# Load order, half-width constants, multiply-add normalising and seven f32 convolution groups in a convolution-plus-MLP kernel on eight cores

## Chip, cores and metric

The kernel runs on the 8 cores of one Trainium2 chip. Each core works on one image of the batch and the cores share nothing. The metric is the device time in microseconds (us) of the slowest core, taken as the median of several executions.

## The reference

The input `x` has the shape (8, 256, 64, 64): image, channel, row, column. What is computed, cut to what matters:

```python
x = x + conv3x3_mean(ln_c(x))          # ln_c: over the 256 channels of a pixel, eps 1e-6; depthwise box filter of 1/9
t = tokens(x)                          # a token is one pixel with its 256 channels
n = ln_t(t)                            # eps 1e-5
a_lo, a_hi = argmax(n[16:32] > .5), argmax(n[32:48] > .5)  # likewise b_lo of 48:64, b_hi of 32:48
mark = n[0] > .5; add = mark & (n[1] > .5); sub = mark & ~(n[1] > .5) & (n[2] > .5)
y_add, y_sub = mlp(ge, Wa, ba), mlp(ge, Ws, bs)            # ge: 2 used positions x 80 features (nibbles, n[65], n[66]); 3 layers, relu between
y = where(add, y_add, where(sub, y_sub, ge))
n[64:80] += 2 * onehot(round(y[0, 50]));  n[72:88] += 2 * onehot(round(y[1, 50]));  n[80] += carry   # all three only where add or sub
out = t + n
```

## The kernel before

A pixel row and the parity of its column give one of 128 partitions; a slot is one pixel for every partition, with its 256 channels along the free axis. There are 32 slots. The image is held twice: `xin` (33 slots, shifted by one for half of the partitions) feeds the convolution, `x1` (32 slots) takes the sum. The convolution is then two matrix products per group of 2 slots: `xin` of slots k, k+1 and of k+1, k+2, each with a banded 128x128 matrix. Group g is slots 2g and 2g+1; there are 16.

The input is loaded in chunks. The chunks of `xin` (`A_CHUNKS`) are called A0 to A4 here: slots 0-4, 5-8, 9-16, 17-24, 25-32. Those of `x1` (`B_CHUNKS`) are B0 to B4: slots 0-5, 6-13, 14-21, 22-27, 28-31, which are groups 0-2, 3-6, 7-10, 11-13 and 14-15. Five engines run lists that are written out by hand, one call a line; each engine issues in that order and waits on semaphores. The order of the lists is what sets the order of the work. By their names in the code:

- SP issues every DMA from one queue: all loads first, then ten stores, each behind a wait (`store_upper`, `store_lower`).
- DVE (VectorE) computes statistics of the input (`x_statistics(a, j)`, two slots in one instruction, L428), then for a whole chunk a chain of six small instructions `in_variance`, `in_root_inverse`, `in_quotient`, `in_deviation`, `in_gain`, `in_shift` (L462 to L491; ACT supplies the square root, `in_root_of`, between them). It adds the convolution's result to `x1` (`add_convolution(g)`, L438), takes the statistics of the sum (`x1_statistics`, L443), and goes through a second such chain for a chunk of B (`out_variance` to `out_gain`, L497 to L530). `marks(b)` (L536), `ranks(b)` and `first_marks(b)` decode the nibbles.
- Normalising, `norm(j)` for one slot, is spread over ACT (L896), DVE and POOL (L262).
- Groups 0 to 8 (`F32_GROUPS` = 9) are convolved in f32 (L1081). For the others the normalised input is split into a high and a low f16 half: `high(i)` on ACT (L902) and `low(i)` on POOL or DVE (L276), and the group is four f16 products (L1086). `SPLITS` says which slots go together: 18-20, 21-24, 25-28, 29-32.
- POOL (GpSimd) builds the features of the MLP (`operators(b)`, L299 to L320, and `features(b)`, L332 to L342).
- PE (TensorE) transposes them (`features_in(b)`, L1102), ACT copies them out (`features_out`, L923), and PE and ACT go in turns through `layer1`, `hidden1`, `layer2`, `hidden2`, `layer2_rest`, `hidden2_rest` and `layer3`, for four quarters q of a chunk. `token_major`, `chosen`, `digits` and `result` bring the outcome back and add it.
- `scale_out(g)` (L912 on ACT, L285 on DVE and POOL) multiplies a group of `x1` by `gain` and adds `shift`.

PE starts with 40 products on zeros (L1061) that depend on no load. An accumulator bank of the convolution serves every other group, so `convolve(g)` waits for `add_convolution(g - 2)`. The identity for the transposes and the ranks come as f32 in `cst` and are copied to bf16 by ACT (`convert_constants`, L863 and L864). The weights of layer 1 are split in three parts by ACT and POOL in turns (`weights_first` on ACT, `weights_rest` on POOL, `weights_second` on ACT, `weights_last` on POOL, `weights_third` on ACT).

Of the kernel before, what the change touches and what calls it, by code (L numbers as in the profile page):

```python
# [36 lines left out]
F32_GROUPS = 9  # L37
SPLITS = ((18, 21), (21, 25), (25, 29), (29, 33))
# [35 lines left out]
K_ID = 0  # L74
K_RANK = K_ID + P
K_IOTA = K_RANK + 3 * NIB
# [45 lines left out]
def build(nc, xin_d, x_d, weights_d, cst_d, band_d, bandf_d, out_d):  # L122
    with ExitStack() as ctx:
# [14 lines left out]
        identb = sb("identb", [P, P], BF16)  # L138
        rankb = sb("rankb", [P, 3 * NIB], BF16)
# [63 lines left out]
        consts_ready = sem("consts_ready")  # L203
# [150 lines left out]
        def _(sp):  # L354
# [9 lines left out]
            awaited = list(range(N_OUT))  # L364
            for i, (lo, hi) in enumerate(LOADS):
                load_in(i)
                if i == 2:
                    sp.dma_start(bandf[:, :, :], bandf_d).then_inc(bandf_loaded, 16)
                    sp.dma_start(weights[:, :], weights_d).then_inc(w_loaded, 16)
                    sp.dma_start(cst[:, :], cst_d).then_inc(cst_loaded, 16)  # L370
                if i == 4:
                    sp.dma_start(band[:, :, :], band_d).then_inc(band_loaded, 16)
                while awaited and i >= 2 and B_CHUNKS[awaited[0]][1] <= lo:
                    load_out(awaited.pop(0))
            for b in awaited:
                load_out(b)
# [14 lines left out]

            store_upper(0)
            store_upper(3)
            store_upper(1)
            store_upper(2)
            store_lower(1)
            store_lower(2)
# [7 lines left out]
        def _(v):  # L405
# [134 lines left out]
            def ranks(b):  # L540
                lo, hi = B_CHUNKS[b]
                if b == 0:
                    v.wait_ge(consts_ready, 2)
# [75 lines left out]
            x_statistics(0, 3)  # L619
            x_statistics(1, 5)  # L620
            x_statistics(1, 7)
            in_root_inverse(0)
            in_variance(0)
            in_quotient(0)
            in_deviation(0)
            in_variance(1)
            in_gain(0)
            in_root_inverse(1)
            in_shift(0)
            in_quotient(1)  # L630
# [12 lines left out]
            in_variance(2)
            in_root_inverse(2)
            add_convolution(1)
            in_quotient(2)
            x1_statistics(0)
            in_deviation(2)
            x1_statistics(1)
            in_gain(2)  # L650
            add_convolution(2)
            in_shift(2)
            x_statistics(3, 23)
            x_statistics(3, 21)
            x1_statistics(2)
            x_statistics(3, 17)
            x_statistics(3, 19)
            add_convolution(3)
            out_root_inverse(0)
            out_variance(0)  # L660
            in_variance(3)
            in_root_inverse(3)
            out_quotient(0)
            in_quotient(3)
            out_deviation(0)
            in_deviation(3)
            out_threshold(0)
            in_gain(3)
            out_gain(0)
            in_shift(3)  # L670
            marks(0)
            add_convolution(4)
            x1_statistics(3)
            ranks(0)
# [382 lines left out]
        def _(pe):  # L1057
# [36 lines left out]
            def features_in(b):  # L1094
                lo, hi = B_CHUNKS[b]
                if b == 0:
                    pe.wait_ge(consts_ready, 1)
# [220 lines left out]
```

## Time and profile before

| | us |
|---|---|
| median of 3 runs | 84.08 (83.92 to 84.6) |
| the profiled execution's own time | 84.96 |
| its span on the slowest core (core 5) | 83.2 |
| spans of the eight cores | 81.9 to 83.2 |
| busy: PE, DVE, ACT, POOL | 69.0, 59.6, 57.3, 40.0 |

The span runs from the first to the last instruction of a core; 1.76 us of the profiled execution lie around it. All durations below are of that one execution, on core 5. A row of the timeline gives start, duration, engine, line, operation, output, inputs and count; in brackets stands how long the engine sat idle just before it and what released it. Where the count is above 1 the duration is that of the whole stretch.

### The profile page before, as it was taken

What the parts mean: (1) busy time and instruction counts of PE and PEld (TensorE: products, weight loads), DVE (VectorE), ACT (ScalarE), POOL (GpSimd) and SP (SyncE); (2) the same over time, 40 slices, a digit from 0 to 9 for tenths busy, and PEclk for the clock granted to TensorE, in tenths of its full rate; (3) what the DMA queues carried; (4) which work ended last, traced back from release to release, by engine and by line L of the source; (5) the groups of instructions that cost most, each with busy time, mean ns of one, the idle gap of its engine ahead of it and who ended that gap; (6) DMA issues with size and microseconds to landing.
All of it is one profiled execution on the core that took longest, in us unless ns stands there. A gap on an engine that the chain in (4) does not pass through costs nothing.

```text
span 83.2 us, 1332 instructions; the slowest of 8 cores (81.9 to 83.2 us)
## 1 busy us (share of the span) xinstructions
PE 69.0 (83%) x356; PEld 31.1 (37%) x356; DVE 59.6 (72%) x186; ACT 57.3 (69%) x121; POOL 40.0 (48%) x116
## 2 busy tenths in 40 slices
PE   4999972999948599969988899969999999999200
PEld 1344421344223043434345343336452553666100
DVE  1124991786996999999995799987899919610650
ACT  6000229340299699999997999969899986897300
POOL 7200000211000469964899436948817888538800
PEclk9999999659999999999999999999999999999975
DMA  1969999999999995000600000000000099998175
GB/s 12 255 105 279 315 309 310 333 347 309 327 335 358 304 277 222 30 12 0 189 0 0 0 0 4 0 0 0 8 0 0 4 271 282 288 283 260 59 227 167
DMA packets 10519, 13.47 MB, mean 162 GB/s; under 512 B 400, under 2 KB 8976, under 8 KB 9872
## 3 DMA queue, kind: packets, MB, share of 16 engines
q1 hardware_dynamic: 10512, 13.39, 54.0%
q8 instruction: 3, 0.05, 0.2%
q14 instruction: 4, 0.03, 0.1%
HBM read 9.19 MB, written 4.19 MB: 161 GB/s over the span
## 4 chain that ended last, share of the span: by engine, by line
PE 34%; DVE 21%; POOL 13%; DMA 11%; ACT 8%; issue 6%; SPq 3%; POOLq 0%; DVEq 0%
DMA consts<-cst 11%; PE ps L1128 10%; PE ps L1081 6%; ACT xin L896 5%; POOL feat L342 4%; DVE out_stat L443 4%; PE ps L1152 4%; PE ps L1147 3%; DVE x L438 3%; DVE in_stat L428 3%; PE ps L1137 3%; PE ps L1117 3%; PE ps L1086 2%; DVE g L536 2%; DVE nlo L276 1%
## 5 line engine op out<-in xcount | busy, mean ns | idle before, releaser
L1081 PE MATMUL ps<-xin,bandf 128*128 128x512 f32 x36 | 18.4, 656 | 4.6 <-ACT xin L896 3.6
L1128 PE MATMUL ps<-h,wsb 128*128 128x384 f32 (+2 forms) x40 | 17.2, 527 | 0.0
L428 DVE BATCH_NORM_STATS2 in_stat<-xin 128x6 f32<-128x512 f32 x17 | 11.1, 690 | 7.8 <-DMA xin<-xoff 7.7
L896 ACT ACTIVATE xin<-xin,norm_shift,norm_gain 128x256 f32<-128x256 f32 x25 | 13.2, 590 | 4.4 <-DVE norm_shift L491 4.4
L912 ACT ACTIVATE x<-x,shift,gain 128x256 f32<-128x256 f32 x24 | 13.0, 597 | 0.0
L1081 PEld LDWEIGHTS ps<-xin,bandf 128*128 128x128 f32 x36 | 7.0, 206 | 14.8 <-issue 11.9
L438 DVE TENSOR_TENSOR x<-ps,x 128x512 f32<-128x512 f32 x16 | 10.8, 676 | 2.4 <-PE ps L1086 1.3
L1061 PE MATMUL ps<-blank 128*128 128x512 bf16 x40 | 10.7, 436 | 1.2 <-DVE blank L412 1.2
L939 ACT ACTIVATE h<-ps 128x384 f32<-128x384 f32 (+2 forms) x20 | 10.3, 513 | 1.6 <-PE ps L1128 1.2
L443 DVE BATCH_NORM_STATS2 out_stat<-x 128x6 f32<-128x512 f32 x16 | 10.8, 690 | 0.0
L932 ACT ACTIVATE h<-ps 128x384 f32<-128x384 f32 (+2 forms) x20 | 9.3, 505 | 0.2
L299 POOL TENSOR_TENSOR ut<-x,out_stat 128x12 f32<-128x12 f32 (+2 forms) x5 | 1.5, 291 | 15.9 <-DVE shift L530 15.9
L885 ACT ACTIVATE in_root<-in_stat,eps 128x8 f32<-128x8 f32 (+2 forms) x5 | 1.5, 297 | 10.0 <-DVE in_stat L428 10.0
L1128 PEld LDWEIGHTS ps<-h,wsb 128*128 128x128 f32 x40 | 6.6, 190 | 4.4 <-issue 3.9
L1061 PEld LDWEIGHTS ps<-blank 128*128 128x128 bf16 x40 | 4.3, 109 | 7.1 <-issue 2.5
L558 DVE STREAM_TRANSPOSE yt<-ps 128x192 f32<-128x192 f32 (+2 forms) x5 | 1.9, 388 | 6.9 <-PE ps L1152 6.9
L342 POOL TENSOR_TENSOR feat<-val,msk 128x198 bf16<-128x198 bf16 (+2 forms) x10 | 6.3, 657 | 0.4
L774 POOL TENSOR_TENSOR w_rest<-wsb,w 128x256 f32<-128x256 f32 x1 | 0.7, 669 | 11.7 <-ACT w L869 11.7
L1117 PE MATMUL ps<-featT,w 128*128 128x192 bf16 (+2 forms) x40 | 5.7, 253 | 0.5 <-ACT featT L923 0.3
L1086 PE MATMUL ps<-nhi,band 128*128 128x512 f16 x14 | 5.3, 379 | 0.9 <-DVE x L438 0.9
L1117 PEld LDWEIGHTS ps<-featT,w 128*128 128x128 bf16 x40 | 3.2, 98 | 6.0 <-issue 2.2
L1086 PE MATMUL ps<-nlo,band 128*128 128x512 f16 x14 | 5.3, 379 | 0.0
(89 smaller groups left out, 110.2 us busy)
## 6 DMA issues: line engine op xcount, KB each, us to landing
xin<-xoff SPq DMA_DIRECT2D x3, 1024.0 KB, 14.8
x<-x SPq DMA_DIRECT2D x2, 1024.0 KB, 19.3
out<-x SPq DMA_DIRECT2D x4, 512.0 KB, 4.2
x<-x SPq DMA_DIRECT2D x2, 768.0 KB, 18.4
out<-x SPq DMA_DIRECT2D x4, 384.0 KB, 2.9
xin<-xoff SPq DMA_DIRECT2D x1, 512.0 KB, 7.2
x<-x SPq DMA_DIRECT2D x1, 512.0 KB, 24.0
out<-x SPq DMA_DIRECT2D x2, 256.0 KB, 2.4
```

What stands on the lines that cost most here:

```text
L342: ins = eng.tensor_tensor(by_part[:, :, 0:PARTS, m * NV:(m + 1) * NV], over(val[:, lo:hi, :].unsqueeze(2), shape), over(mask, shape), ALU. ...
L428: in_st.count(v.bn_stats(in_stat[:, j:j + 2, :].rearrange("p w n -> p (w n)"), xin[:, j:j + 2, :].rearrange("p w c -> p c w")))
L438: v.tensor_tensor(cols, ps[:, BANK_CONV + gr % 2, :].rearrange("p (w c) -> p w c", w=GROUP), cols, ALU.add).then_inc(x1_done, 1)
L443: out_st.count(v.bn_stats(out_stat[:, gr * GROUP:(gr + 1) * GROUP, :].rearrange("p w n -> p (w n)"), x1[:, gr * GROUP:(gr + 1) * GROUP, :] ...
L896: eng.activation(xin[:, j, :], xin[:, j, :], ACT.Identity, bias=norm_shift[:, j:j + 1], scale=norm_gain[:, j:j + 1]).then_inc(n_ready[piec ...
L912: ins = eng.activation(x1[:, k, :], x1[:, k, :], ACT.Identity, bias=shift[:, k:k + 1], scale=gain[:, k:k + 1])
L939: act.activation(h2[:, q, 0:width_of(b)], ps[:, BANK_L2 + q % 2, 0:width_of(b)], ACT.Relu).then_inc(h2_ready, 1)
L1061: pe.matmul(ps[:, BANK_Y, :], blank[:, 0:P], blank[:, :], start=True, stop=True)
L1081: ins = pe.matmul(bank, bandf[:, i, :], xin[:, k + i:k + i + GROUP, :], start=i == 0, stop=i == 1)
L1086: ins = pe.matmul(bank, band[:, i, :], src[:, k + i:k + i + GROUP, :], start=n == 0, stop=n == 3)
L1117: ins = pe.matmul(ps[:, BANK_L1 + q % 2, m * half:(m + 1) * half], w1[:, m, :], featT[:, at:at + half], start=True, stop=True)
L1128: pe.matmul(ps[:, BANK_L2 + q % 2, 0:width_of(b)], w2[:, 0:MAIN], h1[:, q, 0:width_of(b)], start=True, stop=True).then_inc(l2_done, 1)
```

## The change

- SP's loads are reordered. The filter matrices `bandf` go ahead of chunk A1, B0's part of `x1` ahead of A2, and the weights and constants behind A3.
- The identity and the ranks are sent ready-made in bf16 (`halves`, 45 KB of f32 words that are read as bf16), so ACT's two copies go; `cst` keeps 8 KB of its 96 KB.
- `norm` on DVE and POOL multiplies by `norm_gain` and adds `norm_shift`, where it subtracted the mean and multiplied by the gain; so it waits for `in_shift` and no longer for `in_gain`. ACT's `norm` is as it was.
- Seven groups are convolved in f32 and nine from f16 halves; there is one more split (slots 14-16), and the second covers 17-20.
- The lists of all engines are in another order, and some calls are on another engine. The square roots stay on ACT, and so do the relus.

```diff
-F32_GROUPS = 9
-SPLITS = ((18, 21), (21, 25), (25, 29), (29, 33))
+F32_GROUPS = 7
+SPLITS = ((14, 17), (17, 21), (21, 25), (25, 29), (29, 33))
...
-        identb = sb("identb", [P, P], BF16)
-        rankb = sb("rankb", [P, 3 * NIB], BF16)
+        halves = sb("halves", [P, (P + 3 * NIB) // 2], F32)
+        identb = halves[:, 0:P // 2].bitcast(BF16)
+        rankb = halves[:, P // 2:(P + 3 * NIB) // 2].bitcast(BF16)
...
-            eng.wait_ge(in_gain_ready, chunk_of(j) + 1)
-            eng.tensor_scalar(xin[:, j, :], xin[:, j, :], in_stat[:, j, 1:2], norm_gain[:, j:j + 1], ALU.subtract,
-                              ALU.mult).then_inc(n_ready[piece_of(j)], 1)
+            eng.wait_ge(norm_ready, chunk_of(j) + 1)
+            eng.tensor_scalar(xin[:, j, :], xin[:, j, :], norm_gain[:, j:j + 1], norm_shift[:, j:j + 1], ALU.mult,
+                              ALU.add).then_inc(n_ready[piece_of(j)], 1)
...
             weights_rest()
+            norm(pool, 16)
+            norm(pool, 12)
+            norm(pool, 11)
             weights_last()
...
-            scale_out(pool, 4)
-            norm(pool, 25)
-            norm(pool, 29)
+            low(pool, 4)
...
-            def convert_constants():
-                act.wait_ge(cst_loaded, 16)
-                act.activation(identb[:, :], cst[:, K_ID:K_ID + P], ACT.Copy).then_inc(consts_ready, 1)
-                act.activation(rankb[:, :], cst[:, K_RANK:K_RANK + 3 * NIB], ACT.Copy).then_inc(consts_ready, 1)
...
+def half_constants():
...
+    k = np.zeros((P, P + 3 * NIB), np.float32)
+    k[:, 0:P] = np.eye(P)
+    k[:, P:] = np.tile(NIB - np.arange(NIB), 3)
+    return np.ascontiguousarray((k.view(np.uint32) >> 16).astype(np.uint16)).view(np.float32)
```

The counts by engine: ACT keeps 25 `norm` and 12 groups of `scale_out`, has a fifth `high` and loses the two copies. DVE has 5 `norm` in place of 6 and 4 groups of `scale_out` in place of 3. POOL has 3 `norm` in place of 2, a third `low`, and no `scale_out` in place of one group. In B2 to B4, the last part of ACT's list, stand 7 groups of `scale_out` behind `hidden1(2, 0)` where 5 stood. SP's stores begin with B1's upper half, where they began with B0's.

The loads on SP's queue, before (`xin<-xoff` are the loads of A, `x<-x` those of B, and A0 comes in two parts, of 512 and 768 columns; `wsb` are the weights):

```order
L357 DMA xin<-xoff 128x512
L357 DMA xin<-xoff 128x768
L357 DMA xin<-xoff 128x1024
L368 DMA bandf<-bandsf 128x256
L369 DMA wsb<-w 128x740
L370 DMA consts<-cst 128x192
L357 DMA xin<-xoff 128x2048
L361 DMA x<-x 128x1536
L357 DMA xin<-xoff 128x2048
L372 DMA band<-bands 128x256
L361 DMA x<-x 128x2048
L357 DMA xin<-xoff 128x2048
```

and after:

```order
L356 DMA xin<-xoff 128x512
L356 DMA xin<-xoff 128x768
L365 DMA bandf<-bandsf 128x256
L356 DMA xin<-xoff 128x1024
L360 DMA x<-x 128x1536
L356 DMA xin<-xoff 128x2048 x2
L370 DMA wsb<-w 128x740
L360 DMA x<-x 128x2048
L372 DMA halves<-half_k 128x88
L373 DMA band<-bands 128x256
L356 DMA xin<-xoff 128x2048
```

So A2, the first load of 2048 columns, stands behind B0 and ahead of the weights and constants, and A3 follows it at once.

DVE at the second chain of B2, before (`out_sd`, `thr` and `rstd` are the chain's later steps, `g` is `marks(2)`, and `nlo` is `low(2)`):

```order
L497 TENSOR_SCALAR out_var<-out_stat 128x8
L503 RECIPROCAL out_quotient<-out_root 128x8
L510 TENSOR_TENSOR out_quotient<-out_quotient,out_var 128x8
L276 TENSOR_TENSOR nlo<-xin,nhi 128x1024
L515 TENSOR_TENSOR out_sd<-out_quotient,out_root 128x8
L522 SCALAR_TENSOR_TENSOR thr<-out_sd,out_stat 128x8
L524 RECIPROCAL rstd<-out_sd 128x8
L536 TENSOR_TENSOR g<-x,thr 128x512
```

and after (here `nlo` is `low(3)`; the two `x<-ps,x` are `add_convolution(11)` and `(12)`):

```order
L275 TENSOR_TENSOR nlo<-xin,nhi 128x1024
L439 TENSOR_TENSOR x<-ps,x 128x512
L444 BN_STATS out_stat<-x 128x6
L439 TENSOR_TENSOR x<-ps,x 128x512
L504 RECIPROCAL out_quotient<-out_root 128x8
L498 TENSOR_SCALAR out_var<-out_stat 128x8
L511 TENSOR_TENSOR out_quotient<-out_quotient,out_var 128x8
L516 TENSOR_TENSOR out_sd<-out_quotient,out_root 128x8
L523 SCALAR_TENSOR_TENSOR thr<-out_sd,out_stat 128x8
L525 RECIPROCAL rstd<-out_sd 128x8
L537 TENSOR_TENSOR g<-x,thr 128x512
```

Both `low` calls of DVE now stand ahead of this chain, and nothing stands inside it.

POOL between the features of B1 and those of B2, before (`feat` ends `features(1)`, `ut` begins `operators(2)`; `x` is `scale_out(4)`, `xin` is `norm` of slots 25 and 29):

```order
L342 TENSOR_TENSOR feat<-val,msk 128x8x3x11 x2
L285 TENSOR_SCALAR x<-x,gain,shift 128x256 x2
L262 TENSOR_SCALAR xin<-xin,in_stat,norm_gain 128x256 x2
L299 TENSOR_TENSOR ut<-x,out_stat 128x16
L302 TENSOR_TENSOR val<-ut,rstd 128x8x2
```

and after:

```order
L341 TENSOR_TENSOR feat<-val,msk 128x8x3x11 x2
L275 TENSOR_TENSOR nlo<-xin,nhi 128x1024
L298 TENSOR_TENSOR ut<-x,out_stat 128x16
L301 TENSOR_TENSOR val<-ut,rstd 128x8x2
L302 TENSOR_TENSOR u<-ut,rstd 128x16
```

In their place stands one `low` (slots 29-32); the normalising of slots 25 and 29 is on ACT.

## Rows read from the trace of the kernel before

**Rows 1.** The head of the profile's page.

```profile
span 83.2 us, 1332 instructions; the slowest of 8 cores (81.9 to 83.2 us)
```

**Rows 2.** DMA issues on the page: KB each, median us from issue to landing.

```profile
xin<-xoff SPq DMA_DIRECT2D x3, 1024.0 KB, 14.8
...
consts<-cst SPq DMA_DIRECT2D x1, 96.0 KB, 9.0
```

**Rows 3.** Timeline of SP, the issues of the constants and of A3.

```profile
3.04 0.43 SPq L370 DMA_DIRECT2D consts<-cst  x1
...
5.95 0.76 SPq L357 DMA_DIRECT2D xin<-xoff  x1
```

**Rows 4.** Timeline of DVE.

```profile
15.08 2.50 DVE L428 BATCH_NORM_STATS2 in_stat<-xin 128x6 f32<-128x512 f32 x4 [2.23 <-DMA xin<-xoff]
...
19.53 0.69 DVE L438 TENSOR_TENSOR x<-ps,x 128x512 f32<-128x512 f32 x1 [1.05 <-PE ps L1081]
...
27.11 0.17 DVE L475 TENSOR_TENSOR in_quotient<-in_quotient,in_var 128x8 f32<-128x8 f32 x1 [0.46 <-DVE out_quotient L510]
...
37.34 0.69 DVE L536 TENSOR_TENSOR g<-x,thr 128x512 bf16<-128x512 f32 x1
...
46.50 1.22 DVE L276 TENSOR_TENSOR nlo<-xin,nhi 128x1024 f16<-128x1024 f32 x1 [0.51 <-ACT nhi L902]
...
48.04 0.69 DVE L536 TENSOR_TENSOR g<-x,thr 128x512 bf16<-128x512 f32 x1
```

**Rows 5.** Timeline of PE.

```profile
1.18 10.69 PE L1061 MATMUL ps<-blank 128*128 128x512 bf16 x40 [1.18 <-DVE blank L412]
14.13 8.80 PE L1081 MATMUL ps<-xin,bandf 128*128 128x512 f32 x16 [2.26 <-ACT xin L896]
23.99 1.99 PE L1081 MATMUL ps<-xin,bandf 128*128 128x512 f32 x4 [1.06 <-ACT xin L896]
...
54.98 0.62 PE L1102 MATMUL ps<-identb,feat 128*128 128x128 bf16 x8 [0.67 <-POOL feat L342]
```

**Rows 6.** Windows: us, busy of PE, PEld, DVE, ACT, POOL, granted clock, DMA share, GB/s.

```profile
14.13:19.57 5.44, 5.44 (x9) 2.37 (x10) 3.41 (x8) 2.17 (x6) 1.34 (x2) 0.69 1.02 337
...
28.05:68.40 40.35, 36.69 (x212) 16.76 (x212) 35.83 (x104) 38.27 (x76) 29.08 (x86) 1.00 0.19 59
68.40:77.74 9.34, 9.03 (x82) 5.19 (x82) 3.95 (x13) 7.77 (x19) 6.16 (x19) 1.00 0.90 257
...
55.00:77.50 22.50, 22.43 (x178) 12.07 (x178) 14.27 (x52) 19.67 (x43) 14.59 (x53) 1.00 0.45 130
```

**Rows 7.** Timeline of POOL.

```profile
41.64 1.23 POOL L342 TENSOR_TENSOR feat<-val,msk 128x264 bf16<-128x264 bf16 x2
42.86 1.21 POOL L285 TENSOR_SCALAR x<-x,gain,shift 128x256 f32<-128x256 f32 x2
44.06 2.56 POOL L262 TENSOR_SCALAR xin<-xin,in_stat,norm_gain 128x256 f32<-128x256 f32 x2
...
52.63 2.29 POOL L342 TENSOR_TENSOR feat<-val,msk 128x264 bf16<-128x264 bf16 x2
```

**Rows 8.** Timeline of ACT.

```profile
22.35 2.57 ACT L896 ACTIVATE xin<-xin,norm_shift,norm_gain 128x256 f32<-128x256 f32 x5 [3.69 <-DVE norm_shift L491]
...
28.05 3.06 ACT L896 ACTIVATE xin<-xin,norm_shift,norm_gain 128x256 f32<-128x256 f32 x6 [0.69 <-DVE norm_shift L491]
31.20 0.84 ACT L902 ACTIVATE nhi<-xin 128x768 f16<-128x768 f32 x1
...
45.31 1.06 ACT L902 ACTIVATE nhi<-xin 128x1024 f16<-128x1024 f32 x1 [0.51 <-POOL xin L262]
...
55.63 1.02 ACT L923 ACTIVATE featT<-ps 128x1024 bf16<-128x1024 bf16 x1 [0.69 <-PE ps L1102]
...
76.66 1.08 ACT L912 ACTIVATE x<-x,shift,gain 128x256 f32<-128x256 f32 x2
```

**Rows 9.** The chain that ended last, in order of time: start, us, what.

```profile
55.59 1.73 PE ps L1086 x8
```

More of the change, by code:

```diff
@@ L72 @@
 MAGIC = 1.5 * 2.0 ** 23
[L74 to L76 removed]
+K_IOTA = 0
 K_N = K_IOTA + NIB
@@ L361, in load_out @@
                 sp.dma_start(x1[:, lo:hi, :], x_d[:, lo:hi, :]).then_inc(x1_loaded[b], 16)
[L364 to L375, printed above, removed]
+            load_in(0)
+            load_in(1)
+            sp.dma_start(bandf[:, :, :], bandf_d).then_inc(bandf_loaded, 16)
+            load_in(2)
+            load_out(0)
+            load_in(3)
+            load_in(4)
+            sp.dma_start(weights[:, :], weights_d).then_inc(w_loaded, 16)
+            load_out(1)
+            sp.dma_start(halves[:, :], halves_d).then_inc(halves_loaded, 16)
+            sp.dma_start(band[:, :, :], band_d).then_inc(band_loaded, 16)
+            load_in(5)
+            sp.dma_start(cst[:, :], cst_d).then_inc(cst_loaded, 16)
+            for b in range(2, N_OUT):
                 load_out(b)
@@ L669, in _ @@
-            out_gain(0)
+            out_variance(0)
+            out_root_inverse(0)
+            in_variance(3)
+            out_quotient(0)
+            in_root_inverse(3)
+            out_deviation(0)
+            in_quotient(3)
+            out_threshold(0)
+            in_deviation(3)
+            marks(0)
+            out_gain(0)
+            in_gain(3)
+            ranks(0)
+            add_convolution(3)
+            first_marks(0)
             in_shift(3)
-            marks(0)
             add_convolution(4)
-            x1_statistics(3)
@@ L727, in _ @@
             out_variance(3)
-            low(v, 3)
+            add_convolution(14)
             out_root_inverse(3)
+            token_major(0)
             out_quotient(3)
@@ L1185, in _ @@
             layer1(1, 2)
+            layer2(1, 0)
+            convolve(14)
+            layer2(1, 1)
             layer1(1, 3)
-            convolve(12)
-            layer2(1, 0)
-            convolve(13)
-            layer2(1, 1)
+            layer2(1, 2)
+            convolve(15)
+            features_in(2)
             layer2_rest(1)
-            layer2(1, 2)
             layer2(1, 3)
-            features_in(2)
-            convolve(14)
-            convolve(15)
             layer1(2, 0)
@@ L1215, in _ @@
             features_in(4)
+            layer2_rest(3)
             layer2(3, 2)
-            layer2_rest(3)
             layer2(3, 3)
@@ L1291 @@
     weights = lay_out_weights(*(np.asarray(a) for a in (L0_ffn_Wa, L0_ffn_ba, L0_ffn_Ws, L0_ffn_bs)))
-    cst, band = constants(), bands()
+    cst, halves, band = constants(), half_constants(), bands()
     nc = bacc.Bacc("TRN2", target_bir_lowering=False, num_devices=1)
@@ L1309 @@
         off[0:H, 0:SLOTS], off[H:P, 1:IN_SLOTS] = img[0:H], img[H:P]
-        ins.append({"xoff": off, "x": img, "w": weights, "cst": cst, "bands": band.astype(np.float16),
+        ins.append({"xoff": off, "x": img, "w": weights, "cst": cst, "half_k": halves, "bands": band.astype(np.float16),
                     "bandsf": band.astype(np.float32)})
```

258 lines of the change are left out of this document (124 added, 134 removed).

## The prediction

> **What bounds the kernel now.** I read the windows first, since the shares on the page average over stages. From 28.05 to 68.4 us ACT works 38.27 of 40.35 us, and in the last stretch to 77.74 it works 7.77 of 9.34 [rows 6]: it is the fullest engine of the middle. From 55 to 77.5 PE works 22.43 of 22.5 us [rows 6]. So two queues run almost without a gap, ACT's from 22.35 on and PE's from 55, and what can be gained lies in when they start, what stands in them and where they wait. Then I read who releases each late start. ACT begins at 22.35 after 3.69 us of waiting for the shift of chunk A2 [rows 8], whose load DVE awaited until 15.08 [rows 4]. PE's dense stretch begins at 54.98 with the transposes of B2, released by POOL's features [rows 5]. POOL had waited for `marks(2)`, which DVE reached only at 48.04 because `low(2)` stood inside its chain at 46.50, itself waiting for ACT's `high(2)` [rows 4], which waited for POOL's normalising [rows 8].
>
> **Loads.** One queue carries them all, so I read landing against the KB queued up to and with a transfer. The constants, 1,746 KB into the queue, were issued at 3.04 and took 9.0: 12.04 us. A3, at 4,562 KB, was issued at 5.95 and took 14.8: 20.75 us [rows 2, 3]. A2, at 2,770 KB, ended DVE's wait at 15.08 [rows 4]. That is some 316 KB/us between the last two. In the new order A2 stands at 3,072 KB: 16.0 us, 0.9 later. A3 stands at 4,096: 19.3, 1.4 earlier. The weights stand at 4,466: 20.4. The half-width constants and `band` stand at 5,598: 24.0. B0 lands near 12.9 and is then waiting for its adds. The later loads keep their place.
>
> **The first convolutions.** DVE now finishes A0's chain before it touches A1, and ACT normalises slots 1 and 2 at once. I put `convolve(0)` ready at 11.7, just before PE's 40 products on zeros end at 11.87 (1.18 + 10.69), so the gap of 2.26 us [rows 5] closes. Before, that gap was followed by a granted clock of 0.69 over 14.13 to 19.57 [rows 6], a mean of the levels 2.4 and 1.2 GHz: four groups took 8.80 against 4 x 1.99 = 7.96 us [rows 5]. DVE's wait of 1.05 for `convolve(1)` [rows 4] goes with it. What is late next is `convolve(3)`: its bank waits for `add_convolution(1)`, which DVE reaches only behind A2's statistics, near 20.0. With `convolve(2)` over at 17.7, PE stands idle nearly 3 us there, longer than the old gap, so I expect the low clock at groups 3 and 4. Their readers come late, at 26.5 and 27.6 on DVE. At half clock group 3 ends at 24.6 and group 4 between 26.6 and 28.6, so this costs 0 to 1.0; I take 0, since the low stretch before ended while PE was busy.
>
> **ACT's start.** A2's statistics run from 16.0 to 18.5 (2.5 us, rows 4). Behind them DVE has two more statistics (0.61 each), two adds (0.60), another statistic and six small steps (0.1 to 0.2 each): the shift is ready at 22.2. ACT meanwhile has the weights: landed at 20.4, a copy, POOL's subtraction and two more copies, until about 22.45. So ACT starts 0.1 later than at 22.35 [rows 8]. POOL takes three of A2's eight slots. POOL's old form, subtract and multiply, took 1.28 us a slot; multiply and add, on tiles of the same shape in `scale_out`, took 0.61 [rows 7]. I take 0.61 as the nearest row: done at 24.1, ahead of need. At 1.28 they end at 26.1, `weights_last` at 26.8, and ACT, which would want `weights_third` at 26.1, loses 0.7.
>
> **DVE up to B2.** `marks(1)` moves from 37.34 [rows 4] to 35.8: +0.9 for A2's landing, -0.6 since the add of group 0 falls in the wait before it, -0.6 since the add of group 7 now stands behind, +0.3 since A4's chain stands ahead, and -1.5 for the two waits of 1.05 and 0.46 [rows 4]. From there both `low` calls (1.2 each) and all adds to group 12 are in front of `marks(2)`, and its chain is unbroken: 46.5 against 48.04. POOL took 6.9 us from there to PE's start at 54.98. Of this, 1.06 us is `features(2)`'s last pair, 2.29 against 1.23 for the same pair at 41.64 [rows 7], stretched while DVE ran `low(3)`; another 0.4 is small waits. Without them the features are done near 52.0, and PE, in its queue, reaches `features_in(2)` at 52.5: -2.5.
>
> The Trainium skill, "SBUF — State Buffer", Who interferes with whom, says that a DVE instruction with two inputs in SBUF and a GpSimd instruction that reads SBUF exclude each other, the second one blocked until the first ends. The stretched pair bears it out. By that rule `low(2)`, now at 38.5, blocks POOL inside `operators(1)` for up to its 1.2 us. That would move `features(1)` from 41.2 to 42.4, and PE does not come to those transposes before 43.5, so the sum is the same by either.
>
> **PE's queue.** Behind `features_in(2)` PE had 22.5 us of work up to 77.5 [rows 6], with the convolutions of groups 14 and 15 in it, 1.73 [rows 9]. In the new list these stand ahead, and `layer2_rest(1)` and a `layer2` stand behind instead, about 1.0 + 0.85. So PE's work behind is +0.1, and if nothing else held it PE would end 2.4 us earlier. Two groups moved from f32 (1.99, rows 5) to f16 (0.87, rows 9) save PE 2.2 us, at a time when it waits for others: nothing.
>
> **ACT's sum.** This is the tighter one. At the first slot of A3 ACT stood at 28.05 [rows 8]; now it comes there at 28.1 (22.45, 5.05 of work, 0.6 of waiting for `operators(0)` before `scale_out(0)`). Left over from there is more: four more `norm` (0.5 each from 3.06 / 6), one `scale_out` less (1.0), and one `high` of 1.06 in place of 0.84 [rows 8]: +1.2. ACT worked 38.27 + 7.77 = 46.04 of the 49.69 us after 28.05; 3.65 were waits. The wait of 0.51 for POOL's normalising and of 0.69 for the features of B2 [rows 8] go: 2.45 stay, of which 1.57 stand behind 68.4 [rows 6], where PE was the slower. Since ACT now has two more `scale_out` groups in that part, some of these 1.57 are filled. ACT's last instruction, which ended at 76.66 + 1.08 = 77.74, so ends between 28.1 + 47.24 + 0.88 = 76.2 and 77.8: -1.5 to 0.
>
> **The sum.** PE by itself ends 2.4 earlier, ACT by itself 0 to 1.5 earlier. They wait for each other in turns, but ACT's last instruction is a `scale_out` whose store is not the last one, so PE's end may move a little more than ACT's. I take -1.6, next to ACT's good end, because PE is now ahead in the stretch where ACT waited. What follows PE's end (5.7 us to the span's end: the last transposition, the digits, the last store) is kept. The profiled execution would go from a span of 83.2 [rows 1] to 81.6 and from 84.96 to 83.4; the median stood 0.88 below that execution, so I forecast 84.08 - 1.6 = 82.5 us.
>
> **Rivals.**
>
> First, *ACT alone decides and its waits stay*: the two scale groups do not fill the tail, ACT ends at 77.8 and the time is as before, 84.0. For it: 38.27 of 40.35 busy leaves nearly nothing to remove, and 1.2 us of work are added behind 28.05. Against it: two named waits of 1.2 us go.
>
> Second, *PE decides*: ACT keeps up, and the end moves by 2.4 or, if PE also loses its short waits behind 68.4 (9.03 busy of 9.34, rows 6), by 2.7: 81.5. For it: everything that feeds PE (features of B2, B3, B4) is 2 us or more earlier. Against it: ACT's count.
>
> Third, slower: *PE stays at the low clock through groups 3 to 6*. At half clock a group takes 4.0 us; groups 3 to 6 then end at 24.6, 28.6, 32.6 and 36.6 instead of 31.0 for the last. The transposes of B0 stand behind group 6 on PE and come at 36.6, and ACT's `features_out(0)`, due at 32.2, holds everything behind it for some 5 us: 84.1 - 1.6 + 5 = 87.5. Decisive is whether the clock is back by group 5: through group 5 only, group 6 ends at 34.6, ACT loses 2.9, and the time is 85.4. Against it: in the one low stretch recorded PE worked on and the clock returned [rows 5, 6]. The Trainium skill, "TensorE: Matmul & The Clock Gate", Part 1, has activity release the throttle, which speaks against this rival too; that row bears it out.
>
> Fourth, *the reordering does not reach ACT*: if A3 lands as late as it did (20.75), the statistic of slots 23 and 24, which stands inside A2's chain, holds the shift back by 1.4, and of the 1.6 only 0.2 are left: 83.9.
>
> **How the numbers follow.** Forecast (between 81.9 and 83.2): 0.40. PE decides (under 81.9): 0.22. ACT decides or A3 late (83.2 to 84.9): 0.23. The low clock stays or the like (over 84.9): 0.15. A measurement of this kernel tells about 1% (0.84 us) from no change. Faster than 83.24 is the first two, 0.62; between 83.24 and 84.92, 0.23; slower, 0.15. The range leaves about 0.1 off at each end: 80.9, which takes in the second rival with half a microsecond more, to 85.0. The likeliest case's own range is 81.9 to 83.2.
>
> **What would show it.** Right: PE goes from the zeros to `convolve(0)` without a gap; the statistics of A2 begin near 16.0 and A3's first near 19.3; POOL's `norm` takes about 0.6; `marks(2)` begins near 46.5 and `features_in(2)` near 52.5; the pair of `features(2)` takes about 1.2; ACT is busy over 95% up to 70. Wrong: a wait of ACT above 1 us between 22 and 68, a low clock behind 27, or `features_in(2)` earlier by 2 us while the last `layer3` is not, which would say that ACT's count alone decides.

## The result and the profile after

| | us |
|---|---|
| the kernel before, median on the same chip | 84.34 |
| the changed kernel, median of 4 runs | 83.36 (83.16 to 84.7) |
| ratio, 95% interval | 0.9887 (0.9838 to 0.9936) |
| the changed kernel once more, on another chip | 84.25 against 84.89; 0.9892 (0.985 to 0.9933) |

The change makes the kernel about 1.1% faster, some 0.95 us where the forecast had 1.6. The first profiled execution of the changed kernel was a disturbed one (84.7), so the rows below are those of core 0, the slowest, in the profiled execution of the second measurement (84.28), and of the first only one core is shown, for a single point.

The head of its page, its granted clock by slices, and the chain that ended last by engine, to hold against [rows 1]:

```profile
span 82.5 us, 1335 instructions; the slowest of 8 cores (80.9 to 82.5 us)
...
PEclk9999999999758999999999999999999999999985
...
PE 42%; DVE 31%; DMA 16%; SPq 3%; issue 2%; DVEq 0%
```

That chain in order of time (start, us, what), five of its pieces:

```profile
3.05 13.47 DMA xin<-xoff
16.54 2.50 DVE in_stat L429 x4
...
40.25 0.61 DVE x L439
41.00 1.89 PE ps L1082 x8
...
75.16 0.69 PE ps L1148 x16
```

This is the shortest account of the kernel now: the landing of A2, then DVE alone to 40.9, then PE alone to 75.9. ACT, which the forecast called the tighter sum, is not in it. In the chain of before, 8% were ACT and 13% POOL.

DVE's timeline, the rows that answer to [rows 4] (statistics of A2, `marks(1)`, `low(3)`, `marks(2)`):

```profile
16.54 2.50 DVE L429 BATCH_NORM_STATS2 in_stat<-xin 128x6 f32<-128x512 f32 x4 [2.08 <-DMA xin<-xoff]
...
36.35 0.69 DVE L537 TENSOR_TENSOR g<-x,thr 128x512 bf16<-128x512 f32 x1
...
43.18 1.22 DVE L275 TENSOR_TENSOR nlo<-xin,nhi 128x1024 f16<-128x1024 f32 x1
...
47.08 0.69 DVE L537 TENSOR_TENSOR g<-x,thr 128x512 bf16<-128x512 f32 x1
```

PE's timeline, for [rows 5]: the zeros, groups 0 to 2, group 3, group 4, the first product of group 10, the transposes of B2:

```profile
1.18 10.56 PE L1057 MATMUL ps<-blank 128*128 128x512 bf16 x40 [1.18 <-DVE blank L413]
11.58 5.31 PE L1077 MATMUL ps<-xin,bandf 128*128 128x512 f32 x12
21.19 3.12 PE L1077 MATMUL ps<-xin,bandf 128*128 128x512 f32 x4 [4.30 <-DVE x L439]
24.61 2.29 PE L1077 MATMUL ps<-xin,bandf 128*128 128x512 f32 x4 [0.30 <-ACT xin L892]
...
41.00 0.38 PE L1082 MATMUL ps<-nhi,band 128*128 128x512 f16 x1 [0.21 <-DVE x L439]
...
52.98 0.62 PE L1098 MATMUL ps<-halves,feat 128*128 128x128 bf16 x8
```

The gap behind the zeros is gone, the gap ahead of group 3 is there, and group 3 then takes 3.12 us instead of 1.96. The last row carries no wait: PE comes to `features_in(2)` out of its own queue.

POOL for [rows 7] (its three slots of A2, and the last pair of `features(2)`), and ACT for [rows 8] (the weights, the first norm of A2, `scale_out(0)`, `features_out(2)`, its only wait of the middle, its last instruction):

```profile
22.57 1.63 POOL L261 TENSOR_SCALAR xin<-xin,norm_gain,norm_shift 128x256 f32<-128x256 f32 x3 [0.71 <-DVE norm_shift L492]
...
51.70 1.23 POOL L341 TENSOR_TENSOR feat<-val,msk 128x264 bf16<-128x264 bf16 x2
```

```profile
20.70 0.42 ACT L865 ACTIVATE w<-wsb 128x256 bf16<-128x256 f32 x1 [1.32 <-DMA wsb<-w]
...
22.78 1.09 ACT L892 ACTIVATE xin<-xin,norm_shift,norm_gain 128x256 f32<-128x256 f32 x2
...
27.93 1.09 ACT L908 ACTIVATE x<-x,shift,gain 128x256 f32<-128x256 f32 x2 [0.82 <-POOL u L302]
...
53.83 1.02 ACT L919 ACTIVATE featT<-ps 128x1024 bf16<-128x1024 bf16 x1
...
55.69 0.60 ACT L935 ACTIVATE h<-ps 128x512 f32<-128x512 f32 x1 [0.35 <-PE ps L1124]
...
75.00 1.08 ACT L908 ACTIVATE x<-x,shift,gain 128x256 f32<-128x256 f32 x2
```

Windows (us, then busy us of PE, PEld, DVE, ACT, POOL, granted clock, DMA share, GB/s), for [rows 6]: the first three groups, groups 3 and 4, A2 to `marks(1)`, and PE's full stretch:

```profile
11.58:16.89 5.31, 5.31 (x13) 2.09 (x11) 3.01 (x10) 0.25 (x1) 0.00 (x0) 1.00 0.99 323
21.19:28.04 6.85, 5.41 (x9) 1.71 (x9) 6.31 (x25) 5.15 (x12) 3.77 (x9) 0.75 1.00 324
...
16.54:36.35 19.81, 12.30 (x37) 4.84 (x37) 19.22 (x61) 14.18 (x30) 10.39 (x22) 0.91 0.76 252
...
41.00:75.85 34.85, 34.77 (x250) 18.20 (x250) 26.10 (x81) 33.93 (x73) 23.03 (x74) 1.00 0.33 95
```

PE has no gap from 41.0 on (34.77 of 34.85), 14 us earlier than in before. DVE works 19.22 of the 19.81 us from A2 to `marks(1)`. The clock fell, to 0.75 over 21.19 to 28.04, a mix of the levels 2.4 and 1.2 GHz.

One core hides how much cores differ, so here are stages as means over the eight cores of each profiled execution, read from the same rows of each core (A2 is the start of its statistics, the column to the last `layer3` stops where its products start, and the end is what passes from the last instruction of DVE to the end of the span):

| | A2 | A2 to marks(1) | marks(1) to last layer3 | end | span |
|---|---|---|---|---|---|
| before | 14.65 | 21.94 | 39.48 | 2.85 (2.82 to 2.90) | 82.44 |
| changed, first | 15.51 | 20.57 | 38.83 | 3.21 (2.83 to 3.71) | 81.66 |
| changed, second | 15.88 | 20.23 | 38.82 | 3.19 (2.82 to 3.81) | 81.65 |

The column from `marks(1)` to the last `layer3` is rigid: 39.47 to 39.49 over the cores of before, 38.80 to 38.86 over the sixteen of after. So the gain of 0.8 on the mean span is -1.4 to -1.7 in DVE's stage and -0.65 behind `marks(1)`, less 0.9 to 1.2 for the later landing of A2 and 0.35 for an end that has become longer and differs by 1 us between cores. In DVE's stage 0.5 to 0.6 of the gain is waiting (DVE idles 1.51 us there on average before, 1.05 and 0.87 after); the rest is less busy time, 19.5 and 19.4 us instead of 20.4.

### The profile page after: what moved, and what is told of

Same layout as the page of the kernel before. It is cut to its first block, busy times and chain, and to the rows that moved or that the text cites. A ratio compares the mean times of both kernels' runs of the same rounds, so it can differ in the third digit from the quotient of the medians.

```text
span 82.9 us, 1335 instructions; the slowest of 8 cores (80.5 to 82.9 us)
## 1 busy us (share of the span) xinstructions
PE 67.6 (82%) x356; PEld 31.3 (38%) x356; DVE 61.2 (74%) x187; ACT 57.3 (69%) x120; POOL 40.1 (48%) x116
## 4 chain that ended last, share of the span: by engine, by line
PE 50%; DMA 20%; DVE 12%; ACT 8%; SPq 4%; issue 2%; POOL 1%; DVEq 0%
DMA wsb<-w 20%; PE ps L1124 16%; PE ps L1077 7%; PE ps L1082 6%; PE ps L1148 5%; PE ps L1143 4%; PE ps L1133 4%; PE ps L1113 4%; ACT xin L892 3%; SPq L356 3%; PE ps L1098 2%; DVE x L439 2%; DVE nlo L275 1%; DVE g L537 1%; ACT featT L919 1%
## 5 line engine op out<-in xcount | busy, mean ns | idle before, releaser
L1077 PE MATMUL ps<-xin,bandf 128*128 128x512 f32 x28 | 15.9, 718 | 6.2 <-DVE x L439 3.6
L1077 PEld LDWEIGHTS ps<-xin,bandf 128*128 128x128 f32 x28 | 6.0, 223 | 15.6 <-issue 12.0
L1057 PE MATMUL ps<-blank 128*128 128x512 bf16 x40 | 10.7, 437 | 1.2 <-DVE blank L413 1.2
L1082 PE MATMUL ps<-nhi,band 128*128 128x512 f16 x18 | 6.8, 379 | 0.4 <-DVE x L439 0.4
L1082 PE MATMUL ps<-nlo,band 128*128 128x512 f16 x18 | 6.8, 379 | 0.0
L275 POOL TENSOR_TENSOR nlo<-xin,nhi 128x1024 f16<-128x1024 f32 (+1 forms) x3 | 6.0, 2005 | 1.2 <-ACT nhi L898 1.2
## 6 DMA issues: line engine op xcount, KB each, us to landing
x<-x SPq DMA_DIRECT2D x2, 1024.0 KB, 19.5
```

The source lines that it names most:

```text
L1057: pe.matmul(ps[:, BANK_Y, :], blank[:, 0:P], blank[:, :], start=True, stop=True)
L1077: ins = pe.matmul(bank, bandf[:, i, :], xin[:, k + i:k + i + GROUP, :], start=i == 0, stop=i == 1)
L1082: ins = pe.matmul(bank, band[:, i, :], src[:, k + i:k + i + GROUP, :], start=n == 0, stop=n == 3)
```

## Experiments

Ratios are to the kernel before on the same chip; the changed kernel itself stands at 0.989.

**PE's gaps filled.** The first suspicion was the clock.

```diff
+            def fill(n):
+                for _ in range(n):
+                    pe.matmul(ps[:, BANK_Y, :], blank[:, 0:P], blank[:, :], start=True, stop=True)
             convolve(2)
+            fill(12)
             convolve(3)
+            fill(5)
             convolve(4)
+            fill(5)
             convolve(5)
```

> The changed kernel with 22 extra products on zeros on PE: 12 before convolve(3), 5 before convolve(4), 5 before convolve(5), in the gaps of 3.0, 2.5 and 0.6 us that core 6 of the changed kernel shows there (0.21 us each at the high level). The output is the same. Theory 1 (part of the gain is lost because PE's gaps are followed by the low level of the clock, and the slowest core is the one where it hits groups 4 to 6): no group of the first seven takes over 2.1 us on any core, ACT's first features_out no longer waits 1.36 us, the spans of the eight cores close up to 80.0 to 80.8, and the time is 1.0 us under the changed kernel's (ratio to the kernel before 0.975 to 0.98 against its 0.989). Theory 2 (ACT's count alone decides the end, and the clock costs nothing that ACT does not wait for anyway): the same time as the changed kernel, 0.989 within 0.003. Theory 3 (the low level has nothing to do with PE's gaps): the low stretches are still there, at the same places.

Measured: 0.9873 (0.9837 to 0.9909). The granted clock is 0.975 to 0.988 on all cores and group 3 takes 1.95 us, so the low stretches do come from the gaps. But `marks(1)` to the last `layer3` is 38.81, as in the changed kernel, and A2 to `marks(1)` is 20.05, which lies among the 20.02 to 20.57 of the five executions here and below that have the same DVE list and loads and leave the gaps open. So the price of theory 1 is not there: what the low level costs on average can't be told from nothing. What changed was the end: 2.89 on average, at most 3.03. The spans run with the landing of A2 and the weights.

**Loads in the old order.**

```diff
             load_in(0)
             load_in(1)
-            sp.dma_start(bandf[:, :, :], bandf_d).then_inc(bandf_loaded, 16)
             load_in(2)
-            load_out(0)
+            sp.dma_start(bandf[:, :, :], bandf_d).then_inc(bandf_loaded, 16)
+            sp.dma_start(weights[:, :], weights_d).then_inc(w_loaded, 16)
+            sp.dma_start(halves[:, :], halves_d).then_inc(halves_loaded, 16)
+            sp.dma_start(cst[:, :], cst_d).then_inc(cst_loaded, 16)
             load_in(3)
+            load_out(0)
...
```

> The changed kernel with the loads back in the old order (filter matrices, weights and constants behind A1, B0 behind A2), all else as changed. By the reasoning of the forecast A2 lands about 1 us earlier (15.0), A3 about 1.3 later (20.6), and the statistic of slots 23 and 24, which stands inside A2's chain, holds the shift of A2 and with it ACT's start back to about 22.6, convolve(3) waits as long for its bank (to 21.3) and the time is 0.5 to 1.2 us above the changed kernel's. If ACT's start hangs on the weights' late landing instead (ACT awaited them until 20.62 on core 6 of the changed kernel, with the shift ready at 21.8 and its first norm at 22.70), the early weights give back what A3 takes, and the time is the changed kernel's within 0.3 us.

Measured: 1.0125 (1.009 to 1.016), 2 us slower than with the new order, and for neither reason given. DVE on core 0:

```profile
17.51 0.69 DVE L439 TENSOR_TENSOR x<-ps,x 128x512 f32<-128x512 f32 x1 [4.43 <-DMA x<-x]
18.12 2.49 DVE L429 BATCH_NORM_STATS2 in_stat<-xin 128x6 f32<-128x512 f32 x4
```

The new list has the add of group 0 ahead of A2's statistics, and with the old loads B0 lands behind A2: DVE stands 4.43 us waiting for B0 with A2's statistics queued behind it. A2's statistics begin at 18.02 on average instead of 15.88; the two later columns are 19.78 and 38.81. List and loads belong together, and the loads' share cannot be priced alone.

**The old form of norm.**

```diff
-            eng.tensor_scalar(xin[:, j, :], xin[:, j, :], norm_gain[:, j:j + 1], norm_shift[:, j:j + 1], ALU.mult,
-                              ALU.add).then_inc(n_ready[piece_of(j)], 1)
+            eng.tensor_scalar(xin[:, j, :], xin[:, j, :], in_stat[:, j, 1:2], norm_gain[:, j:j + 1], ALU.subtract,
+                              ALU.mult).then_inc(n_ready[piece_of(j)], 1)
```

> The changed kernel with norm on DVE and POOL as before in form: subtract the mean, multiply by the gain (it still waits for the shift, so nothing else moves). By the forecast POOL's three slots of A2 take 1.28 us each instead of 0.54, weights_last comes 2.2 us later, and ACT loses about 0.7 us waiting for it: 0.7 us above the changed kernel. If the form costs time only off the path: the same time within 0.3 us. DVE's norm is expected to take the same in both forms (0.35 us a slot).

Measured: 0.9997 (0.9973 to 1.0021), 0.9 us slower. POOL and DVE on core 0:

```profile
21.50 3.64 POOL L261 TENSOR_SCALAR xin<-xin,in_stat,norm_gain 128x256 f32<-128x256 f32 x3 [0.69 <-DVE norm_shift L492]
25.11 0.67 POOL L780 TENSOR_TENSOR w_last<-w_rest,w_second 128x256 f32<-128x256 f32 x1
```

```profile
25.11 0.69 DVE L476 TENSOR_TENSOR in_quotient<-in_quotient,in_var 128x8 f32<-128x8 f32 x1 [0.42 <-DVE out_sd L516]
```

The size of the form is as expected, 1.21 against 0.54 us a slot. The way is another: `weights_last`, 2 us later behind the three slots, falls on a step of DVE's chain that takes 0.17 otherwise, and that step ends with it (25.80 and 25.78). A2 to `marks(1)` grows by 0.45 to 20.67; the rest of the 0.9 is not in the chain.

**More work for ACT, and more for PE, in the full stretch.**

```diff
             hidden2_rest(0)
+            for i in range(2):
+                act.activation(spare[:, i, :], weights[:, G_W1:G_W1 + 2 * P], ACT.Copy)
             scale_out(act, 3)
```

> The changed kernel with two more copies on ACT (256 columns of 128 partitions each, 0.4 us apiece, into tiles that nobody reads) behind hidden2_rest of chunk 0, near 46 us. Theory 2 (ACT's count decides): the end moves by the whole 0.8 us. Theory 3 (PE's queue behind features_in(2) decides, ACT has slack of 0.3 to 1 us there): 0 to 0.3 us. A mix, in which the two queues wait for each other in turns: 0.4 to 0.6.

```diff
             layer2(2, 1)
+            pe.wait_ge(x1_done, 15)
+            for _ in range(4):
+                pe.matmul(ps[:, BANK_CONV, :], blank[:, 0:P], blank[:, :], start=True, stop=True)
             features_in(3)
```

> The changed kernel with four more products on zeros (0.86 us together) on PE in its full stretch, ahead of features_in(3), near 59 us, into a bank that nobody reads then. Theory 3 (PE's queue decides behind features_in(2)): the end moves by 0.86 us, ratio 0.999. Theory 2 (ACT alone): nothing, 0.989. A mix, as the run with 0.84 us more on ACT had it (0.995): 0.3 to 0.6 us, 0.993 to 0.996.

Measured: ACT 0.9951 (0.9924 to 0.9979), PE 0.9992 (0.9961 to 1.0022). The traces are clearer than the times: from `marks(1)` to the last `layer3` it is 39.04 with more ACT (+0.2 for some 0.7 us of copies), and 39.67 with more PE (+0.85 for 0.86). PE's queue decides there and ACT has slack. The time of the ACT run is 0.5 above the changed kernel, of which this chain holds 0.2; the intervals of the two overlap, and where the rest would be is not shown.

**ACT's start.** The spans of the first run followed the landing of the weights, 2.1 us ahead of ACT's first norm of A2. So the weights of layer 1 were sent apart and earlier, and then also the statistic that waits for A3 was taken out of A2's chain. The changed kernel ran beside them.

> The changed kernel itself, unaltered, on the same chip as the next three, to compare them with: 0.989 of the kernel before, within 0.005. Its cores are expected to differ by what the last runs showed: ACT's first norm of A2 stands 2.1 us behind the landing of the weights on the cores where that comes late, and the span is that start + 58.9 us where the clock stays high, and up to 1.4 us more where the low level hits groups 4 to 6.

```diff
-            load_in(4)
-            sp.dma_start(weights[:, :], weights_d).then_inc(w_loaded, 16)
+            sp.dma_start(weights[:, 0:G_W2], weights_d[:, 0:G_W2]).then_inc(w1_loaded, 16)
+            load_in(4)
+            sp.dma_start(weights[:, G_W2:G_N], weights_d[:, G_W2:G_N]).then_inc(w_loaded, 16)
```

> The changed kernel with the weights' load in two: the first 416 columns between A2 and A3, the others behind A3. Theory W (ACT's start on the slow cores hangs on the landing of the weights, 19.2 to 20.9 us, through three steps of ACT and POOL): the copies are done before the shift of A2 is ready, ACT's first norm of A2 waits for DVE's shift on every core (21.4 to 22.2), and the slowest core gains 0.4 to 0.8 us on the changed kernel. Theory S (the shift, held by the statistic of slots 23 and 24 from A3, is as late): A3 lands 0.6 us later, so the shift does too, and nothing is gained. Theory 1 (the clock sets the slowest core): nothing is gained either, the slowest core is still one with a clock under 0.96.

```diff
             in_root_inverse(2)
-            x_statistics(3, 23)
...
             x1_statistics(2)
+            x_statistics(3, 23)
```

> As the last, and the statistic of slots 23 and 24 on DVE stands behind x1_statistics(2) instead of inside A2's chain. The shift of A2 then waits for nothing of A3. Theory W and S together: the shift is ready 0.9 to 1.3 us earlier (20.3 to 20.9), convolve(3)'s bank is free 0.7 us earlier, ACT's first norm of A2 starts at 20.5 to 21.0 on all cores, and with 53.4 us from that start to ACT's end on every core the time is 1.0 to 1.5 us under the changed kernel's. If ACT then waits for the shift of A3 (27.1 on core 7, 0.8 ahead of its reader), 0.3 to 0.6 of it goes again. If PE or the clock decide: the changed kernel's time.

Measured: 0.9892 (0.985 to 0.9933) unaltered, 0.9905 (0.9873 to 0.9938) with the weights earlier, 0.9916 (0.9885 to 0.9948) with both. Theory W falls: with the weights earlier, A3 stands behind them, and the shift of A2 is ready at 22.47 on average instead of 21.99. In the last one ACT starts 0.65 earlier (21.82 against 22.47 on average), waits 0.76 more for a statistic, and comes to `scale_out(0)` no earlier, since that waits for POOL and POOL for DVE's `out_gain(0)`. A2 to `marks(1)` is 20.39 to 20.42 on all eight cores, and DVE idles for only 0.67 us of it: in this run DVE's own list sets the stage.

**All of these with the gaps filled** (10, 5 and 5 products).

> As the last, with the products on zeros as well (10 before convolve(3), 5 each before convolve(4) and (5)). If the low level costs the slowest core something beside the start of ACT: 0.3 to 0.8 us under the run without them, granted clock over 0.975 on all cores. If not: the same within 0.2 us.

Measured: 0.9861 (0.9829 to 0.9894), 0.5 us below the run without the products, at the edge of the intervals. The rigid stages are the same (20.39, 38.82); A2 began 0.33 earlier, and the end shrank from 3.30 to 2.86. So the products act on the end, at 79 us, not on the convolutions at 21.

**The code transfer.** The DMA lines of 77 to 83 us on core 0 of the changed kernel (GB/s in 40 slices; landing of the last stores), and the transfer of the instruction queue in 75.75 to 76.75:

```profile
GB/s 212 294 300 283 297 243 38 10 17 24 48 276 307 300 277 294 239 335 304 290 284 304 283 297 304 253 69 24 20 20 24 14 0 0 0 0 0 0 0 0
...
out<-x SPq DMA_DIRECT2D x1, 384.0 KB, 3.7
out<-x SPq DMA_DIRECT2D x1, 256.0 KB, 3.4
...
q8 instruction: 1, 0.02, 11.3%
```

The last store ends with nearly a microsecond at some 20 GB/s, a sixteenth of the rate, which reads as one DMA engine behind the other fifteen. From 75.8 us on, before that store is issued, one code packet held an engine for 11.3% of 16 engine-microseconds, 1.8 us. The next run has 22 more instructions of PE, ahead of everything, and leaves the gaps open.

```diff
-            for _ in range(WARM):
+            for _ in range(28):
+                pe.matmul(ps[:, BANK_Y, 0:64], blank[:, 0:P], blank[:, 0:64], start=True, stop=True)
+            for _ in range(WARM - 6):
                 pe.matmul(ps[:, BANK_Y, :], blank[:, 0:P], blank[:, :], start=True, stop=True)
```

> The changed kernel with 22 more instructions' worth of PE code ahead of everything: 28 tiny products on zeros (64 columns) and 34 large ones in place of 40 large ones; the gaps before convolve(3) to (5) stay, so the low level of the clock after them stays as well. It tells apart why the run with products in the gaps had a shorter end. In the changed kernel 2.8 to 3.8 us pass from DVE's last instruction to the end of the span (the last store), in the kernel before 2.8 to 2.9 and in the run with the products in the gaps 2.8 to 3.1; in both unaltered kernels a transfer of the instruction queue q8 falls between 74.8 and 77.5 us, in the run with the products at 70.0 to 71.0. Theory F (that code transfer holds one of the 16 DMA engines back and the last stores land behind it; only the number of PE's instructions moves it): it now comes near 70 to 71.5, the end takes 2.8 to 3.1 us on all cores though the granted clock is as in the changed kernel (0.94 to 0.99), and the time is 0.2 to 0.5 us below the changed kernel's: a ratio of 0.983 to 0.987 to the kernel before. Theory C (the longer end goes with the low clock): ends of up to 3.8 us remain, and the ratio is 0.989.

Measured: 0.9854 (0.9827 to 0.9881), with the clock at 0.936 to 0.963. The transfer starts at 70.4 to 71.9 us, the ends are 2.83 to 3.03, and the two stages ahead of them stand as they were (20.11, 38.82). Its slowest core, core 5, in the same stretch:

```profile
GB/s 0 0 34 270 300 294 287 283 232 48 0 41 259 307 294 287 290 297 246 273 311 307 283 283 297 290 243 62 0 0 0 0 0 0 0 0 0 0 0 0
...
out<-x SPq DMA_DIRECT2D x1, 384.0 KB, 2.8
out<-x SPq DMA_DIRECT2D x1, 256.0 KB, 2.4
```

No tail at a sixteenth, and the last store lands in 2.4 instead of 3.4 us. Theory C falls, and what theory F forecast came: in all five kernels with 20 or 22 more PE instructions the longest end is 2.92 to 3.03, in the seven profiled executions without them that have the new loads 3.35 to 3.81. The gain in time, 0.3 us, lies inside the intervals; the ends are the clearer sign.

The mechanism of theory F is not shown to the end, as the kernel before has the transfer at the same place. On its eight cores it starts at 75.2 to 77.6 us and holds an engine for 0.9 to 1.6 us, and yet no end there is over 2.90. Core 5 of before, 77 to 83 us:

```profile
q8 instruction: 1, 0.02, 1.0%
...
out<-x SPq DMA_DIRECT2D x2, 256.0 KB, 2.4
out<-x SPq DMA_DIRECT2D x1, 384.0 KB, 2.8
```

So a transfer among the last stores is not enough by itself. In the changed kernel it holds its engine for 0.9 to 2.4 us: on two cores of the second execution where it starts at 75.7 us it holds it 0.94 and 2.40, and the ends are 2.95 and 3.77. Why it holds its engine longer there, and whether that is all, stays open.

**Work taken from ACT.**

```diff
             low(pool, 4)
+            scale_out(pool, 3)
...
-            scale_out(act, 3)
```

(with the 22 products of the first run)

> The run with the products on zeros in PE's gaps (22, as in the first run), and scale_out of group 3 moved from ACT (1.08 us near 45.4) to POOL, behind low(4), where POOL waits 1.6 us. If ACT's count alone decides (53.4 us from its first norm of A2 to its end on every core, whatever the clock): ACT needs 52.4 us, and the time is 1.0 us below that run's: a ratio of 0.975. If PE is full by then too (it works without a gap from 44 us on): 0.3 to 0.6 below, 0.980 to 0.984. If POOL's features of B2 are pushed back (they come at 47.1 to 52.0): no gain or a loss.

Measured: 0.9832 (0.9801 to 0.9864), the fastest of the study, 0.4% under the run it builds on, which is inside the intervals. From `marks(1)` to the last `layer3` 38.75: 1.08 us less on ACT brings 0.07.

**Eight f32 groups** on top of that: `F32_GROUPS = 8`, slots 16 to 20 split in one piece, one `high` and one `low` fewer.

> The run with 22 products on zeros in PE's gaps and scale_out of group 3 on POOL, and with eight f32 groups in place of seven: slots 16 to 20 are split in one piece, so ACT has one conversion less (0.55 us net), POOL 1.1 us less of low, and PE no longer waits 1.2 us for the first low before group 7 (it takes 1.98 us in f32 instead of 0.87). The runs so far say that PE's queue, full from the bank of group 10 on (near 40.3), decides the end: 0.86 us more on PE there moved ACT's and PE's last instructions by 0.83, 0.84 more on ACT by 0.2, 1.08 less on ACT by 0.1. If so, only an earlier start of that full stretch counts: ACT comes to the hidden layers of chunk 0 some 0.5 earlier, PE's waits of 0.57 and 0.70 there shrink, and the time is 0.2 to 0.5 us below the run with POOL's scale_out (0.983): 0.977 to 0.981. If DVE, which works without a wait from 28 to 50, sets the bank of group 10: the same as that run within 0.2 us. If the larger low (2.7 us on POOL) comes late for group 8: up to 0.4 us slower.

Measured: 0.9968 (0.9932 to 1.0003), slower. PE did lose the wait of 1.2 us, but DVE and POOL on core 0 show:

```profile
34.35 0.79 DVE L498 TENSOR_SCALAR out_var<-out_stat 128x8 f32<-128x8 f32 x1
```

```profile
32.49 2.62 POOL L275 TENSOR_TENSOR nlo<-xin,nhi 128x1280 f16<-128x1280 f32 x1 [1.84 <-ACT nhi L898]
```

DVE's step takes 0.79 instead of 0.26 and ends with POOL's `low` (35.14 and 35.11). A2 to `marks(1)` is 20.83 instead of 20.11, and PE's end follows it: 38.74 behind `marks(1)` again, and the mean span is 0.67 longer (81.76 against 81.09). So what lengthens DVE's stage comes back nearly in full in the span. The Trainium skill, "SBUF — State Buffer", Who interferes with whom, has a `tensor_scalar` of DVE in a 2-port mode, as well as a DVE instruction with two SBUF inputs, share a port pair with GpSimd that whoever issues first holds for a whole instruction. These rows agree: POOL issued first, and DVE's step ends with it; the mode itself they do not show.

## Why the forecast came out as it did

The direction held: 82.5 was forecast and 83.36 measured, beside a kernel before that itself stood at 84.34 instead of 84.08. Of the 1.6 us about 0.95 came. The 83.36 lies just above what the forecast gave as its likeliest range (81.9 to 83.2), where it had put two other cases, ACT alone deciding and a late A3; neither came. That the time lies well inside the outer range (80.9 to 85.0) says little for the mechanism. By its steps:

- *Loads.* Right within 0.7 us. Forecast: A2 0.9 later, at 16.0, A3 at 19.3, weights at 20.4. A2's statistics begin 0.86 and 1.23 later (means), A3 lands at 18.6 and 19.0, the weights at 20.0 and 20.3, and A3 held DVE for 0.34 at most, so the fourth rival is out.
- *ACT's start.* Right as a time: forecast 22.45, found 22.23 and 22.47 (means). But it was set against core 5's 22.35, and the mean of before was 21.51, so it moved by 0.7 and 1.0 and not by 0.1. POOL's slot takes 0.54 (0.61 forecast).
- *First convolutions.* The gap closed and a longer one opened ahead of `convolve(3)`, 3 us forecast, 1.9 to 4.3 found, with the low clock behind it. The low clock behind 27 us, which the forecast had named as a sign of being wrong, stood on 8 of the 16 cores of the two executions (granted clock 0.50 to 0.92 over 27 to 30 us). Its price was taken as 0, and on 71 of 72 cores of the nine profiled executions that leave the gaps open, `features_out(0)` waits for nothing. On one it went part of the way of the third rival, in the first profiled execution (core 6, span 82.9):

```profile
27.96 3.75 PE L1077 MATMUL ps<-xin,bandf 128*128 128x512 f32 x4 [0.62 <-DVE x L439]
...
34.20 0.81 ACT L919 ACTIVATE featT<-ps 128x768 bf16<-128x768 bf16 x1 [1.36 <-PE ps L1098]
```

  Group 5 took 3.75 us instead of 1.98, ACT waited 1.36 and ended 1.4 later than elsewhere behind its first norm. Without this core A2 to `marks(1)` of that execution is 20.33.
- *DVE up to `marks(1)`.* This is the first term that failed. Forecast: 19.8 us behind A2 against 22.26 on core 5 of before, 2.5 less. Found: 20.57 and 20.23 against a mean of 21.94, 1.4 and 1.7 less. Core 5 was one of two cores of that execution with the low clock in 14.13 to 19.57 (0.69; the six others 1.00), and the wait of 1.05 in [rows 4] stood on those two alone; others waited 0.3 to 1.2 for loads there, and the fastest needed 21.33. The term of 1.5 for two waits was read from one of these two cores as if it were the kernel's: on average DVE's idle time in the stage fell by 0.46 and 0.64. The wait of 0.46 did not go either: the same step waits 0.46 to 0.49 in the changed kernel, and what for is not shown. The other three terms (-0.6, -0.6, +0.3) together held: DVE's busy time in the stage fell by 0.9 and 1.1.
- *`marks(1)` to PE's end.* `marks(2)` follows 10.74 behind (10.7 forecast), the pair of `features(2)` takes 1.23, and PE's work behind `features_out(2)` grew by 0.14 (0.1 forecast). Sum: -0.66, forecast -0.9. The blocking of POOL by `low(2)` that the forecast allowed for came too, and cost nothing. On core 0 a step of `operators(1)` took 1.34 us (39.01 to 40.35) while `low(2)` ran on DVE (39.05 to 40.25); the same step takes 0.23 in `operators(2)`.
- *ACT's sum.* Wrong as a bound. ACT's first norm to its end fell from 55.5 to 53.4 us on average, and it ends 0.28 behind PE in both kernels. On core 0 it is busy 97% of the time from that norm to 70 us, which the forecast had named as a sign of being right, and still does not decide. The runs with more work for PE and for ACT show that PE's queue decides and ACT follows: the mechanism of the second rival, with DVE in front of it, an engine that the opening paragraph of the forecast did not name as a bound.
- *What follows PE's end is kept.* The second term that failed. The end grew by 0.35 on average and by up to 1.0 us, and it is paid in full where it falls on the slowest core, as on core 0 of the second execution (3.81). The run with a shifted code transfer gives it back (ends of 2.83 to 3.03) and leaves the stages ahead of it as they were.

The forecast's -1.6 was a middle between PE's 2.4 and ACT's 0 to 1.5. PE's figure was 1.1 to 1.2 in the runs (0.9 to 1.2 for A2, -1.4 to -1.7, -0.65), ACT's did not count, and the end took 0.35 back: -0.8 on the mean span, -0.95 in time.

## What to carry over

A wait that is to be removed is a term of the sum only if most cores show it; read it on all of them before pricing it, above all behind a stretch with a low clock. To find which of two full engines decides, add a microsecond to each: here 0.85 of 0.86 came back from PE and 0.2 of 0.7 from ACT, while 95% busy had pointed at ACT. And reorder loads and lists as one thing: an instruction that waits for a late load holds everything behind it on its engine.

## Not expected of the hardware

- The trace lists transfers of instructions among those of the core's 16 DMA engines: one packet of about 0.02 MB held an engine for 0.9 to 2.4 us at 75 to 77 us, and in the changed kernel the last store landed up to 1.0 us later (3.4 instead of 2.4). Twenty-two more instructions on PE moved the packet to 70 to 72 us, and the late landings were gone. In the kernel before, a packet at 75 to 78 us did no such harm.
- POOL's subtract-and-multiply takes 1.21 us for a 128x256 f32 slot, multiply-and-add 0.54, with two pointer scalars in both; DVE takes 1.38 us for four slots in either form.
- The low clock behind PE's gaps cost nothing that can be told from the spread, as long as the engines that wait for PE had other work: 20.05 us from A2 to `marks(1)` with the gaps filled, 20.02 to 20.57 without. On one core of 72 it did not end in time and cost 1.4.
